# A vision tower on eight cores: the experts' weights in four transfers instead of one, and a newly searched order of steps

## What was changed

The step `move.W_e` becomes four steps, each of half of the columns of one of two blocks of rows (384 KB); the first also brings the 8 KB of the router. Any of them can be issued by ScalarE or SyncE, and the last waits for the first weights (`setup.rest`) alone. The planning model gets one clock for all larger transfers, `carrier`: each transfer has a time that it occupies, and a later one is put behind it. The assumed durations of `move.qk` and `move.heads` change a little, and `SEQUENCE`, all of its 1,200 or so places, is replaced by what a search with this model gave. In it `move.W_e0` is ScalarE's and the other three are SyncE's.

```diff
     for part, made in enumerate(("hi", "lo")):
-        either(f"move.qk{part}", {"SP": (1040, 4000), "ACT": (900, 4000)}, f"qkv.{made} move.heads0-{D_STACK} move.heads1-{D_STACK}")
+        either(f"move.qk{part}", {"SP": (1000, 3900), "ACT": (1000, 3900)}, f"qkv.{made} move.heads0-{D_STACK} move.heads1-{D_STACK}")
     for n in (0, 1):
-        either(f"move.heads{n}", {"SP": (520, 4800), "ACT": (460, 4800)}, f"move.qk0 move.qk1 fixed.psc5-{D_STACK}")
+        either(f"move.heads{n}", {"SP": (440, 3900), "ACT": (440, 3900)}, f"move.qk0 move.qk1 fixed.psc5-{D_STACK}")
...
-    once.append(("move.W_e", {"ACT": (1300, 7300)}, None, None, ["setup.b16", "setup.bias1_b", "setup.rest"]))
+    for n, issued in enumerate((1150, 500, 500, 500)):
+        once.append((f"move.W_e{n}", {"ACT": (issued, issued + 3200), "SP": (issued, issued + 3200)}, None, None,
+                     ["setup.rest"] if n == 3 else ["setup.b16", "setup.bias1_b"]))
...
+def carried(step):
+
+    return {"move.x": 1150.0, "move.W_e": 1600.0, "move.qk": 1200.0, "move.heads": 1200.0, "move.max": 100.0, "move.rows": 600.0,
+            "experts.out": 900.0, "setup.biases_e": 800.0}.get(step if step == "setup.biases_e" else step.rstrip("0123456789"), 0.0)
...
-    FILLER, KEPT_FREE = 170.0, 100.0
+    FILLER, KEPT_FREE, LEAD = 170.0, 100.0, 1200.0
...
-        "move.W_e": "170A",
-        "move.heads0": "299S 370S 448S 631S 637S 859S 925A 989S",
...
+        "move.W_e0": "168A",
+        "move.W_e1": "160S",
+        "move.W_e2": "192S",
+        "move.W_e3": "200S",
+        "move.heads0": "321S 366S 431S 655S 736S 888S 967S 1025S",
...
+        carrier = 0.0
...
             ns, late = engines[e]
+            if carried(k[0]):
+                carrier = max(start + self.LEAD, carrier) + carried(k[0])
+                late = carrier + late - self.LEAD - carried(k[0]) - start
...
-        ADDENDS, FLOATS, REST, ROUTER, EXPERTS = 6, 2, 12, 4, 2
+        ADDENDS, FLOATS, REST, ROUTER, EXPERTS = 6, 2, 12, 4, 5
...
+        def expert_weights(engine, n):
+
+            c, half = divmod(n, 2)
+            if n < 3:
+                engine.wait_ge(*done("setup.b16"))
+                engine.wait_ge(*done("setup.bias1_b"))
+            columns = slice(half * NE * HC, (half + 1) * NE * HC)
+            engine.dma_start(We[:, c, NE:][:, columns], w_e[:, c, columns]).then_inc(experts_loaded, 16)
+            if n == 0:
+                engine.dma_start(We[:, :, 0:NE], w_r).then_inc(experts_loaded, 16)
...
+                elif step.startswith("move.W_e"):
+                    expert_weights(sp, numbered(step)[1][0])
...
-            def expert_weights(i):
-                act.wait_ge(*done("setup.b16"))
-                act.wait_ge(*done("setup.bias1_b"))
-                for dst, src in ((We[:, :, NE:], w_e), (We[:, :, 0:NE], w_r)):
-                    act.dma_start(dst, src).then_inc(experts_loaded, 16)
-
```

More of the change, by code:

```diff
@@ L241, in step_table @@
     for w, loaded, copied, rounded, taken, bias in (("b", "setup.b16 setup.bias", (574, 677), (370, 460), (670, 760), (1340, 1438)),
-                                                    ("e", "move.W_e setup.biases_e", (1380, 1495), (870, 966), (1680, 1772), (2930, 3024))):
+                                                    ("e", "move.W_e0 move.W_e1 move.W_e2 move.W_e3 setup.biases_e", (1380, 1495), (870, 966), (1680, 1772), (2930, 3024))):
         for name, engines, after in (
@@ L1568, in _ @@
                    "experts.exp": gate_exponentials,
-                   "move.x": patches_fetched, "move.W_e": expert_weights, "move.qk": lambda i, part: part_to_scratch(act, i, part),
+                   "move.x": patches_fetched, "move.W_e": lambda i, n: expert_weights(act, n), "move.qk": lambda i, part: part_to_scratch(act, i, part),
                    "move.heads": lambda i, n: heads_from_scratch(act, i, n), "move.rows": lambda i: rows_to_units(act, i)}
```

## The computation

```python
h = tokens(x)                      # 14 x 14 patches @ W_map + b_map, class row, positions
                                   # layernorm over a whole image, 12-head softmax attention (per-head 16 x 16 q, k, v), residual
h = concatenate([cls_tok, h], 1)   # 198 rows of 192 per image
h = h + attn(_layernorm(h))        # 12 heads, everything rounded to a 2^-8 grid, no softmax
h = h + ffn(_layernorm(h))         # 8 experts of 192 x 192, the two with the largest router scores, weighted

def _L0_ffn_ref(x, router_w, router_b, expert_w, expert_b):
    scores = jnp.einsum('bsh,eh->bse', x, router_w) + router_b
    probs = jax.nn.softmax(scores, axis=-1)
    top_probs, expert_ids = jax.lax.top_k(probs, K)
    y = jnp.einsum('bsh,edh->bsed', x, expert_w) + expert_b
    out_k = jnp.take_along_axis(y, expert_ids[..., None], axis=2)
    w = top_probs / (jnp.sum(top_probs, axis=-1, keepdims=True) + 1e-09)
    return jnp.einsum('bsk,bskh->bsh', w, out_k)
```

## Baseline

| what | value |
|---|---|
| median of 3 runs | 292.68 us (291.65 to 293.92) |
| profiled execution, its own time | 291.83 us |
| profiled execution, span of the slowest core (core 5) | 289.6 us |
| spans of the eight cores | 282.5 (core 3) to 289.6 us |
| granted clock from 57.9 to 72.4 us, the eight cores | 0.53 to 0.63 |
| granted clock from 86.9 to 123.0 us, core 3; core 5 | 1.00; 0.73 |
| mean granted TensorE clock of the eight cores | 0.926 to 0.969 |
| busy share on core 5: TensorE, VectorE, ScalarE, GpSimd | 94%, 80%, 61%, 29% |
| DMA over the span | 21.70 MB, 75 GB/s |

### Profiler output for the unedited kernel

One profiled execution on the slowest core, in us unless ns is written; L12 is line 12 of the kernel. 1 busy time (PEld: TensorE's weight loads), 2 busy tenths in 40 slices (PEclk: granted clock), 3 DMA queues, 4 the chain that ended last, 5 costly groups with the idle time before them and its releaser, 6 DMA issues.

```text
span 289.6 us, 9148 instructions; the slowest of 8 cores (282.5 to 289.6 us)
## 1 busy us (share of the span) xinstructions
PE 271.8 (94%) x3404; PEld 223.1 (77%) x3404; DVE 231.3 (80%) x566; ACT 178.0 (61%) x334; POOL 85.3 (29%) x132
## 2 busy tenths in 40 slices
PE   7999999879997998999999989999999999999993
PEld 7898787758887876597698768768887778879882
DVE  7667978935697779548988699887889998899995
ACT  2047568433675697559697979868758685862100
POOL 7633140433265418010446300200233200223210
PEclk9999999955796698579999999999999999999998
DMA  7924223802152253422014630104325430100010
GB/s 159 280 65 127 45 47 84 250 6 43 44 128 43 46 129 87 84 91 61 3 25 88 168 87 4 24 4 87 108 55 164 91 101 13 38 29 28 0 41 21
DMA packets 27811, 21.70 MB, mean 75 GB/s; under 512 B 12447, under 2 KB 24885, under 8 KB 27769
## 3 DMA queue, kind: packets, MB, share of 16 engines
q1 hardware_dynamic: 24649, 15.02, 21.7%
q10 hardware_dynamic: 3120, 6.11, 7.3%
HBM read 13.89 MB, written 6.08 MB: 69 GB/s over the span
## 4 chain that ended last, share of the span: by engine, by line
PE 65%; DVE 20%; issue 7%; POOL 4%; ACT 3%; DVEq 0%; ACTq 0%; POOLq 0%
PE P L1335 12%; PE P L1314 6%; PE P L1372 4%; PE P L1404 4%; DVE acc L1830 4%; PE P L1325 4%; PE P L1166 4%; PE P L1363 4%; PE P L1229 3%; PE P L1254 3%; PE P L1298 3%; DVE nm L1640 2%; PE P L1233 2%; PE P L1231 2%; PE P L1230 2%
## 5 line engine op out<-in xcount | busy, mean ns | idle before, releaser
L1640 DVE TENSOR_REDUCE nm<-P 99x4 fp32r<-99x788 f32 x48 | 45.5, 970 | 4.8 <-PE P L1298 4.6
L1458 ACT ACTIVATE PA<-P 99x792 f32<-99x792 f32 x48 | 37.9, 831 | 15.9 <-PE P L1314 15.9
L1432 ACT ACTIVATE S<-P 99x792 int16<-99x792 f32 x48 | 39.6, 829 | 9.7 <-PE P L1325 4.7
L1830 DVE SCALAR_TENSOR_TENSOR acc<-P,gate,acc 128x192 f32<-128x192 f32 (+1 forms) x91 | 36.5, 415 | 3.2 <-PE P L1233 1.0
L1189 PE MATMUL P<-W_map_high,XT_high 128*99 128x192 f32 x96 | 25.6, 267 | 0.8 <-DVE XT_low L800 0.8
L1190 PE MATMUL P<-W_map_low,XT_high 128*99 128x192 f32 x96 | 24.6, 256 | 0.0
L1404 PE MATMUL P<-ones 99*99 99x99 f32 x174 | 24.0, 265 | 0.6 <-ACT PA L1458 0.3
L1191 PE MATMUL P<-W_map_high,XT_low 128*99 128x192 f32 x96 | 24.5, 255 | 0.0
L1335 PE MATMUL P<-PA,xp 99*32 99x198 f32 x384 | 23.6, 361 | 0.7 <-DVE acc L1830 0.6
L1335 PE MATMUL P<-SB,vB 99*32 99x198 f32 x384 | 23.6, 361 | 0.0
L797 ACT ACTIVATE SB<-S 99x792 f32<-99x792 int16 x26 | 22.2, 861 | 1.9 <-PE P L1325 1.5
(11 more groups left out here) (195 smaller groups left out, 729.2 us busy)
## 6 DMA issues: line engine op xcount, KB each, us to landing
stB<-heads_scratch SPq DMA_DIRECT2D x15, 297.0 KB, 3.4
heads_scratch<-parts SPq DMA_DIRECT2D x28, 148.5 KB, 3.3
XT<-x_dram ACTq DMA_DIRECT2D x12, 294.0 KB, 3.0
qk_high<-nm SPq DMA_DIRECT2D x96, 0.8 KB
SB<-w_e_dram ACTq DMA_DIRECT2D x1, 1536.0 KB, 7.7
XT<-x_dram SPq DMA_DIRECT2D x4, 294.0 KB, 7.1
out_dram<-acc SPq DMA_DIRECT2D x5, 192.0 KB
heads_scratch<-parts ACTq DMA_DIRECT2D x4, 148.5 KB, 2.8
```

What stands on the lines that cost most here:

```text
L1432: return nc.scalar.activation(dst, src, ACT.Copy, scale=scale)
L1458: nc.scalar.activation(PA[0:T, (PAIRS * i + p) % D_PARTS].rearrange("p h c r -> p h (c r)"), bank(f"soft.psc{p // 2}", i, p % 2)[0:T, :, 0 ...
L1640: v.tensor_reduce(nm[:, i % D_MAX, p], scores[:, :, :, 1:], AX.X, ALU.max, negate=True)\
L1830: v.scalar_tensor_tensor(acc[r, d, t, :], bank(f"experts.pe{u}", i)[r, o + e * W:o + (e + 1) * W], gate[r, i % D_XTC, t, 2 * q + e:2 * q + ...
```

## Expected

TensorE, busy for 94% of the span, was taken to set the pace. Half of 10.3 us for pause and clock, plus one microsecond of the later fall, made 6 us off the median: 286.5 us, range 280.5 to 294.

## Timing with the edit

Change in run time: -6.0%.

| what | before | after |
|---|---|---|
| median | 293.3 us of 4 runs (291.65 to 295.63) | 276.22 us of 4 runs (274.94 to 279.47) |
| ratio to before | | 0.9398 (95% interval 0.9295 to 0.9501) |
| profiled execution, its own time | 291.83 us | 277.44 us |
| its spans, eight cores | 282.5 to 289.6 us | 272.4 to 275.6 us |
| its mean granted clock, eight cores | 0.926 to 0.969 | 0.981 to 1.000 |

The account below looks back on a forecast made before the run.

Parts of the forecast that it names:

- first link: At 49.9 to 59.9 us, maxima copies share DMA engines with the 1536 KB weights; TensorE stands 2.7 us, then its clock falls.
- The small copy shares the DMA engines with the weights and comes late: Image 1's maxima copies, issued from 52.5 us, share DMA engines with the 1536 KB issued at 49.9 us, taking 7.7 us.
- The pause costs 2.7 us and 5.9 and 1.7 us of clock, of which I count half: Slowest core: pause until 59.9 us, 2.7 us; matmuls at 0.53, 5.9 us; 14.4 us at 0.88, 1.7 us; half of 10.3.
- The later fall, absent on core 3, is worth at most 7.1 us, of which I count one: Core 5's clock of 0.73 over 36 us; core 3, without it, ends 7.1 us earlier; one microsecond counted.
- the two sums at stake: Pause and clock behind it on the slowest core, 10.3 us; the later clock fall, at most 7.1 us.
- The search knows the pause and fills it: TensorE's pause until 59.9 us: a search modelling transfers that delay each other lets the program know and fill its 2.7 us.
- Three quarters of the bytes now lie in the maxima's own queue, which could hold them up: SyncE's queue: three pieces each delay a maxima copy, two falls instead of one, 296 us; slower by over 1%: chance 0.18.

## Afterwards

### Why the prediction was wrong

It forecast 286.5 us (280.5 to 294), faster by over 1%, and the kernel took 276.22 us. The direction and the first link were right; the size was not.

The main cause: before, one 1536 KB transfer of the experts' weights was issued at 49.9 us, a small copy of row maxima right behind it came late, TensorE stood for 2.7 us on the slowest core (2.4 to 4.9 us over the eight) and went on 0.20 us after that copy had landed, on every core. Its granted clock fell to 0.50, 1.2 GHz, and fell again later on most cores. In the new order this copy is issued about two microseconds earlier, beside the first piece of the weights and ahead of the rest, and lands at 55.6 to 57.4 us instead of 59.6 to 62.7 us, before TensorE comes to its scores; the pause is gone, and the mean clock of the slowest core went from 0.926 to 0.981. With the clock held up by matmuls that nobody reads, in the old order and with the copy still late, seven of eight cores ended at 275.9 to 277.3 us.

- "The small copy shares the DMA engines with the weights and comes late": right. With one such copy issued earlier and another thereby pushed behind the weights, the pause grew to 4.6 to 7.6 us and the kernel took 295.26 us. With 672 of the 1536 KB sent 30 us earlier, it shrank to 0.68 to 2.31 us, though the copy still took 5.5 to 7.2 us from its last issue.
- "The pause costs 2.7 us and 5.9 and 1.7 us of clock, of which I count half" (5.15 of 10.3 us): this halving is the first step that failed. Filling the pause alone with matmuls that nobody reads gave back 7.4 us by the medians (286.21 beside 293.56 us) and 7.0 us by the median core, with the copy as late as ever, and in its profile the two cores that then had the highest clock (0.997 and 0.990) ended at 275.8 and 275.2 us, where the best core of the profile before had 282.5 us.
- "The later fall, absent on core 3, is worth at most 7.1 us, of which I count one": the second step that failed, and the larger. Core 3 was no measure of an undisturbed core: it had lost its clock once itself (mean 0.967). A core's span rises with its loss of clock: with the pause and a later one of 1.41 us both filled, the old order took 276.5 us on one core at a clock of 1.000 and 277.3 us on another; before, it took 282.5 us at 0.967 and 289.6 us at 0.926. By this some 13.1 us of the slowest core are clock (289.6 - 276.5). After, core 0 has 1.000 and 273.0 us, core 4 has 0.981 and 275.6 us: 2.6 us. So the clock gave an estimated 13.1 - 2.6 = 10.5 us of the 14.0 us between the two profiled spans (289.6 and 275.6). The other 3.5 us (276.5 - 273.0) lie between the two orders at full clock. They look like lateness and not like a better order further on: with the pauses filled the scores behind the late copy started at 61.5 us on that core, in part because the useless matmuls themselves ran until then, and the old order reached 272.6 us at a clock of 0.999, on one core of one execution, when 672 KB were sent earlier.
- Taken whole, the two sums at stake are 10.3 + 7.1 = 17.4 us, near the 17.1 us measured by the medians. That closeness is partly luck: the profiled spans differ by 14.0 us, the 7.1 us left out what core 3 had lost itself, and a fall on three cores is still there.
- "The search knows the pause and fills it": wrong, if useless matmuls are meant. The page counts 188 records of the matmuls that nobody reads after and 174 before, and at 56 to 67 us core 4 has no wait of 0.2 us. The order avoids the pause, mainly by moving the copy ahead; the scores also come somewhat later.
- "Three quarters of the bytes now lie in the maxima's own queue, which could hold them up": it cost TensorE no wait there. With all weights in one transfer again and the new order kept, the spans were 272.6 to 275.8 us against 272.4 to 275.6 us. The copy did land later with the four pieces (4.4 to 5.6 us after its last issue, against 2.1 to 2.2 us on seven cores and 7.7 us on one with a single transfer), but in time.
- The cut into four is named in the change's title and is not what pays. The old order with four transfers issued back to back took 291.94 us beside 293.56 us, within the range of the kernel before. Whether the cut adds something within the new order stays open (280.98 us in one piece, 276.22 us in four, in separate comparisons).

The step I left out altogether is the metric. It takes the slowest of eight cores, and each core draws anew whether a short pause costs it the clock: with both pauses filled, in the profiled execution, seven cores took 277.3 us or less, the eighth 282.4 us, and the kernel 284.54 us. A change that removes the first pause removes draws on all cores.

### What to carry to other kernels

A wait of TensorE has to be priced with the clock behind it: compare the spans of cores that kept their clock with those that did not, in the same profile, and take the whole difference to the slowest core as what is at stake. Where no core kept it, as here, that difference is too small (7.1 us of some 13): fill the pause with matmuls that nobody reads and measure. Look for small copies that the next matmuls need and that are issued just behind a large transfer, on whatever queue; issuing them first, with other work for TensorE until they land, was worth far more than cutting the transfer. When one copy moves up in a queue, ask which one it pushes behind the transfer.

### What the runs showed of the hardware

TensorE's clock fell to 0.50 after pauses much shorter than the 2.7 us that I took for the cause: after 0.70 us on one core and not after 0.68 us on another, in the same program at the same place (they had stood for 0.56 and 0.58 us shortly before), and after 0.80 and 0.78 us on one core but not after 1.12 and 0.77 us on another. In the kernel after, all eight cores stood for 0.80 to 0.82 us at 78 to 79 us; three fell at 80.9 to 81.2 us, and the five others kept the clock even behind a pause of 1.36 to 1.47 us at 89 to 90 us. The length of the pause alone does not decide it; core by core it looked like chance, and two cores with pauses of 0.70 and 0.68 us, of which the first fell three times and the second once, ended 12.3 us apart (286.7 and 274.4 us). The Trainium skill, "TensorE: Matmul & The Clock Gate", section "HAM oscillation — how this bites in real kernels", says that waits for DMA between bursts of matmuls bring the clock down again and again. The first fall of the kernel before agrees, on all eight cores, behind a wait for a copy. The further one between 89 and 101 us, on six cores, stands at a pause of 1.41 us that VectorE ended, so here it was not DMA alone. Once down for the first time, the clock of the kernel before stayed at 0.50 for 17 to 20.5 us on every core, although TensorE was busy for 12.46 of 14.5 us there on core 5.

A copy of 0.8 KB whose issue followed that of 1536 KB on another engine's queue within 2 us landed 7.8 to 11.0 us after its last issue had begun (59.59 us on core 5) and was used 0.2 us later. For the copy that the kernel before has behind the same transfer it was 6.2 to 8.4 us. Cutting the transfer into four issued back to back did not shorten that (7.1 to 9.0 us); sending 672 of the 1536 KB early did, to 5.5 to 7.2 us. A copy whose last issue stood 0.2 to 0.35 us ahead of the 1536 KB landed within 2.2 us on seven cores and after 7.7 us on the eighth.
